# Twenty-four tiles fetched by rows on SyncE, eight on ScalarE, and twelve selected tiles in place of eighteen

## The diff under test

SyncE fetches tiles 64, 115, ..., 625 of each layer by rows, ScalarE four other tiles of each layer: 128 transfers of 1 KB for a tile, each with an address from a register, spread over the tiles before the one that needs it and planned to end twelve tiles ahead. The sixteen addresses of a batch are loaded from a small table that is fetched once and multiplied by VectorE. Each of the two engines has two buffers of 128 x 256. These tiles get no gather on GpSimd. The selected tiles of the first layer become twelve, 28 apart, in place of eighteen, 19 apart.

```diff
--- before.py
+++ after.py
@@ -32,11 +32,11 @@
 CH = 500
 NC = 5
 NG = 16
-SP_TILES = []
-ACT_SPANS = ([], [])
+SP_TILES = [64 + 51 * j for j in range(12)]
+ACT_SPANS = ([(16, 102), (90, 184), (196, 360), (360, 540)], [(24, 150), (138, 262), (410, 500), (488, 585)])
 ACT_TILES = [tile for spans in ACT_SPANS for _, tile in spans]
 ACT_FIRST = (0, len(ACT_SPANS[0]))
-HOT_TILES = [254 + 19 * j for j in range(18)]
+HOT_TILES = [256 + 28 * j for j in range(12)]
 BY_ROWS = set(HOT_TILES) | {l * T + tile for l in range(2) for tile in SP_TILES + [tile for _, tile in ACT_SPANS[l]]}
 ROW_LEAD = 12
 ROW_AT = 16
@@ -262,6 +262,7 @@
         GS8 = ei[:, 0:512].bitcast(U8).rearrange("p (s f) -> p s f", f=4 * D)
         GA = di[:, 0:512].bitcast(F32).rearrange("p (s f) -> p s f", f=256)
         GA8 = di[:, 0:512].bitcast(U8).rearrange("p (s f) -> p s f", f=4 * D)
+        row_at = ei[0:len(SP_TILES) + len(ACT_TILES), 512:640]
         mask = sb("mask", [128, NW], F32)
         df, sf, aq, offf, rowf = lay(hT[:, :, :].rearrange("p k n -> p (k n)"), *[((T,), F32)] * 3, ((NA,), F32), ((NB,), F32))
 
@@ -752,6 +753,9 @@
                 n = l * T + t
                 for u in range((0 if l == 0 else AHEAD) if t == 0 else t + AHEAD - 1, min(T, t + AHEAD)):
                     dve_select(e, l * T + u)
+                if l == 0 and t == 8:
+                    e.wait_ge(s_ix, 16)
+                    e.tensor_scalar(row_at, row_at, 4 * D, None, ALU.mult).then_inc(s_at, 1)
                 if l == 0 and t in X_LOW:
                     dve_low_x(e, X_LOW[t])
                 if l == 0 and t + 3 in HOT_TILES:
@@ -1237,6 +1241,10 @@
             e.dma_start(H1[N:N + 1, :], h1w[0:1, 0, :]).then_inc(s_zrow, 16)
             e.wait_ge(s_zrow, 32)
 
+        def sp_indices(e):
+
+            e.dma_start(row_at, src_rows[0:len(SP_TILES) + len(ACT_TILES), :]).then_inc(s_ix, 16)
+
         def bytes_of(table):
             return table.bitcast(U8).rearrange("(o n) f -> o (n f)", o=1)
 
@@ -1281,6 +1289,7 @@
 
         def sp_layer(e, l):
             if l == 0:
+                sp_indices(e)
                 sp_zero_rows(e)
             for t in range(T + (TAIL if l == 0 else 2)):
                 n = l * T + t
```

## The computation

```python
for l in range(2):                                   # first block
    W = einsum('rb,bio->rio', coeff[l], basis[l])    # 8 edge types
    all_h = einsum('ni,rio->rno', h, W)
    msg = all_h[etype, src] * norm
    h = segment_sum(msg, dst, 2500) + bias[l]        # relu after the first
x = layernorm(x + h)
h = x @ W_in + b_in                                  # second block
for l in range(3):
    h = relu((segment_sum(h[src], dst) / deg) @ W_agg[l] + h @ W_self[l] + b_hid[l])
x = layernorm(x + h @ W_out + b_out)
```

## The kernel as it stood

| what | before |
|---|---|
| median of three runs | 1962.13 us (1962.03 to 1964.41) |
| the profiled execution's own time | 1963.25 us |
| its span | 1961.4 us |
| TensorE matmul busy | 1703.3 us (87%) |
| GpSimd busy | 1276.4 us (65%) |
| VectorE busy | 1228.8 us (63%) |
| ScalarE busy | 495.1 us (25%) |
| DMA, mean | 114 GB/s |

### One profiled run, no edit

How to read it: one execution, slowest core, us unless ns; L and a number is a source line. 1 busy time by engine, 2 the same in 40 slices (tenths; PEclk the granted TensorE clock), 3 DMA queues, 4 the chain that set the end, 5 groups by cost and what they waited for, 6 DMA issues and landing times.

```text
span 1961.4 us, 32300 instructions
## 1 busy us (share of the span) xinstructions
PE 1703.3 (87%) x10003; PEld 1418.7 (72%) x10003; DVE 1228.8 (63%) x4083; ACT 495.1 (25%) x1040; POOL 1276.4 (65%) x1307
## 2 busy tenths in 40 slices
PE   5687788988889888888889988999998889999997
PEld 4665576777777776776777777778777777777775
DVE  8978767787677677676677764454554454322344
ACT  2012121211121112122232225444112212533332
POOL 7777777777777777777777777777777775000011
PEclk9999999999999999999999999999999999999999
DMA  7334453444344334444444445554444442210011
GB/s 265 105 110 119 128 155 110 116 110 111 109 114 112 109 111 115 116 134 127 126 138 120 132 133 161 159 149 136 124 118 122 124 130 80 77 50 0 10 41 46
DMA packets 148682, 223.13 MB, mean 114 GB/s; under 512 B 79261, under 2 KB 104508, under 8 KB 148508
## 3 DMA queue, kind: packets, MB, share of 16 engines
q0 software_dynamic: 61152, 166.68, 30.1%
q1 hardware_dynamic: 51260, 40.65, 7.1%
q10 hardware_dynamic: 36096, 13.70, 2.6%
HBM read 203.66 MB, written 17.27 MB: 113 GB/s over the span
## 4 chain that ended last, share of the span: by engine, by line
PE 58%; DMA 24%; POOL 8%; issue 4%; DVE 4%; ACT 0%; DVEq 0%; ACTq 0%; POOLq 0%
PE bank L1163 21%; DMA RY<-in_x,si 12%; DMA RY<-H,si 12%; PE bank L1005 10%; PE bank L1426 9%; POOL RY L390 8%; PE bank L725 3%; PE bank L1055 2%; PE bank L988 2%; PE bank L1392 2%; PE bank L1436 2%; PE bank L1498 1%; PE bank L1070 1%; PE bank L1122 1%; DVE RY L669 1%
## 5 line engine op out<-in xcount | busy, mean ns | idle before, releaser
L1163 PE MATMUL bank<-RY 128*128 128x128 f32 x5088 | 735.1, 287 | 195.0 <-DMA RY<-in_x,si 108.7
L1163 PEld LDWEIGHTS bank<-RY 128*128 128x128 f32 x5088 | 660.3, 196 | 277.6 <-DMA RY<-in_x,si 133.2
L390 POOL DMA_INDIRECT RY<-in_x,si x627 | 639.4, 1020 | 194.6 <-issue 144.1
L390 POOL DMA_INDIRECT RY<-H,si x630 | 599.6, 952 | 191.9 <-issue 141.6
L669 DVE TENSOR_SCALAR RY<-iot,c,wgt 128x128 f32<-128x128 f32 x1290 | 449.3, 359 | 317.1 <-PE bank L1163 315.3
L834 ACT CAST RY<-bank 128x320 uint8<-128x320 f32 x215 | 91.1, 424 | 557.4 <-PE bank L988 533.7
L1426 PE MATMUL bank<-Ar,hs 125*128 125x500 f32 x800 | 203.9, 405 | 0.0
L661 DVE TENSOR_TENSOR RY<-RY,bank 128x256 f32 x430 | 178.9, 416 | 38.3 <-issue 25.8
L547 DVE TENSOR_SCALAR RY<-iotN,bcol 128x320 bf16<-128x320 f16 x645 | 202.4, 314 | 0.0
L1005 PE MATMUL bank<-RX,RY 128*128 128x256 f32 x704 | 185.9, 393 | 7.6 <-issue 3.8
L1487 POOL TENSOR_TENSOR x1b<-x1b,bo 125x256 f32<-125x256 f32 x20 | 14.9, 744 | 272.8 <-DMA x1b<-X 272.8
(11 more groups left out here) (159 smaller groups left out, 1535.1 us busy)
## 6 DMA issues: line engine op xcount, KB each, us to landing
RY<-H,si POOLq DMA_INDIRECT x630, 2.8
RY<-in_x,si POOLq DMA_INDIRECT x627, 2.8
Ad<-RY ACTq DMA_DIRECT2D x215, 40.0 KB
A<-Ad SPq DMA_DIRECT2D x22, 312.5 KB, 4.0
D<-Ad SPq DMA_DIRECT2D x14, 305.2 KB
RX<-in_basis ACTq DMA_DIRECT2D x2, 2048.0 KB, 22.7
AhG<-Ad SPq DMA_DIRECT2D x6, 610.4 KB
H<-RY SPq DMA_DIRECT2D x23, 128.0 KB
```

Of the source, the lines that this page charges most:

```text
L390: e.indirect_dma_start(G[0:k, slot, :], None, table, bass.IndirectOffsetOnAxis(ap=index[0:k, t:t + 1], axis=0)).then_inc(s_land[slot], 16)
L1163: mm = e.matmul(bank[2 + wg % 3][:, c * 128:(c + 1) * 128], rows, S[0:k, n % NSS, :], start=(i == 0 and not ahead), stop=(i == TA - 1))
```

## Measured

New time over old: 0.9822, so faster.

The changed kernel takes 1928.11 us (median of 8 runs, 1923.36 to 1931.26), the kernel before 1962.12 us (8 runs, 1961.12 to 1964.87). The ratio is 0.9822, with a 95% interval of 0.9808 to 0.9836: 34 us faster. The profiled execution took 1925.74 us.

A forecast was written before the change was run, and what follows sets the result against it. GpSimd's gathers were taken to bound both layers of the message sum. From 1962.12 us, 32 us for fewer gathers and 14 us for fewer selections save 46 us, 4 us are taken back: 1920 us, range 1909 to 1942.

The forecast's parts named there:

- The main cause of the gain: GpSimd's queue in both layers: 32 tiles taken away, six given back, 26 gathers fewer at 1.25 us, 32 us saved.
- the matmuls which TensorE drops with the six selections: TensorE, message sum: 6 x 20 matmuls of 0.39 us dropped, counted as no gain since TensorE isn't last there.
- The stretches: Gathers beside VectorE's selection matrices: six selections fewer save six times 2.4 us, 14 us.
- what is given back: Second layer: TensorE goes from 93% to about 96% busy and now and then holds the gathers, 4 us lost.
- work off the path: Row fetches on the queues of SyncE and ScalarE: added work, with no time charged to the kernel.
- The saving of the prediction: Message sum of both layers: 32 us from fewer gathers plus 14 us from fewer selections, 46 us.
- The row itself: SyncE's and ScalarE's queues: 0.34 us a row, 43 us for a tile's 128, address loads unpriced; SyncE has 64 us.
- The way to the slower side: SyncE: over 0.5 us a row, some 8 us behind a tile, TensorE waits at 24 tiles, near 2060 us; slower 0.10.

## Review

### Why the prediction was right in sum, and where it missed

The forecast was 1920 us (1909 to 1942) with 0.87 for faster; 1928.11 us was measured, 34 us faster than 1962.12 us. In what follows a gather is one indirect transfer of GpSimd; they follow each other every 1.25 us, 0.95 us busy and 0.30 us between. A stretch is what a gather takes beyond 0.95 us, a hold what the gap before one takes beyond 0.30 us.

**The main cause of the gain, 26 gathers fewer at 1.25 us, was right.** GpSimd's gathers run almost without a break through both layers and set their length. The change takes 26 of 1272 away, 32.5 us. With 13.2 us of stretches less, 0.8 us of others more and 8.5 us of holds more this adds up to 36.4 us; in the profiled executions the last gather started 35.85 us earlier. With the 32 tiles by rows alone and the eighteen selected tiles kept, the kernel took 1932.73 us against 1964.35 us before beside it: nearly the whole gain. The prediction also said that the matmuls which TensorE drops with the six selections give nothing by themselves, and that was right: with twelve selected tiles and no tile by rows, 120 matmuls fewer, the kernel took 1960.89 us against the same 1964.35 us.

**The stretches were mis-sized in the single one.** The prediction took 2.4 us for each gather that VectorE's selection blocks, from one row that was among the longest. The eighteen stretches sum to 35.3 us, 1.96 us each, so six fewer are 11.8 us, not 14; that the twelve that stay came out a little shorter (1.84 us each) made it 13.2 us.

**The step that failed is the one on what is given back.** The prediction took 4 us back because the fuller second layer would push TensorE from 93% to 96%, so that it would hold the gathers now and then, and it put the row fetches down as work off the path, at nothing. The holds of the gathers grew by 8.5 us, and neither cause was TensorE's load: with the row transfers left out, and again with them in place but the twenty loads for the node degrees moved to ScalarE's queue, TensorE was 92 to 93% busy between 1250 and 1350 us and held no gather in the second layer. The holds came from how the rows are brought in:

- 2.65 us (and 0.16 us just behind) because VectorE waited 6.80 us for the small table of row numbers, in a stretch where it is full. With VectorE's multiplication of that table at tile 16 in place of tile 8 this hold was gone. The kernel took 1925.23 us, which by itself isn't clear of the changed kernel's time; the trace shows it.
- 5.3 us because SyncE, full with rows at 0.45 to 0.50 us each, issued the degree loads late; ScalarE, which converts what they bring, waited 65.6 us for them, and TensorE for ScalarE. With these loads on ScalarE's queue and all rows kept, the waits were 1.7 us, the hold was gone and the kernel took 1922.14 us.
- The rest, 0.3 us, lies where the second layer's gathers wait for the first layer's result (1.8 us in place of 1.5 us).

The saving of the prediction, 46 us, was within about 1 us of what the trace shows; what is given back was 4.5 us too low. That it came this close is luck, as the 4 us stood for a cause that held nothing.

**The row itself was priced too low, and it didn't matter.** The prediction took 0.34 us a row, 43 us a tile, from ScalarE's stores, which also have an address from a register, and left the address loads without a price. A row alone took 0.23 us, but with its share of the address loads 0.41 us, which is 52 us a tile, and SyncE has 64 us for a tile.

**The way to the slower side had the right place and the wrong victim.** The prediction feared that a row costs SyncE over 0.5 us, so that the tiles come late, TensorE waits for them and the kernel ends near 2060 us. (Its terms give a little more: 24 tiles at 8 us, less a lead of 15 us in each layer, are 162 us on 1920 us.) TensorE waited 0.2 us in all for rows. Where SyncE did run out of time, it was another load behind the rows in its order that was late.

Open stays how far the 8 us between the runs of the changed kernel (1923 to 1931 us; before: 1961 to 1965 us) come from these holds being longer in some executions. The two variants without the second hold (the degree loads on ScalarE's queue; no row transfers) spread over 2.1 and 2.5 us in four runs each, which fits, but only one execution of each was profiled.

### What to carry to other kernels

Price work that moves to an idle queue in two ways: what it costs, and who stands behind it in that queue's order; an engine that spends 80% of its time on row transfers (52 of 64 us here) leaves no room where it also has loads that others wait for. A one-time helper, such as a small table that an engine must wait for, belongs at a point of the order where it has surely landed, above all when that engine is full. When a stretch repeats, take the mean of all its occurrences from the timeline, not the one row that caught the eye.

### What the runs showed of the hardware

- A transfer of one 1 KB row with an address from a register held SyncE's queue 0.228 us and ScalarE's 0.235 us (medians); a load of sixteen addresses took 1.25 us on SyncE; together a row took 0.41 us of SyncE.
- The row right behind a large load in the same queue held it longer: 0.54 to 1.83 us behind loads of 305 KB, in most places over 1.1 us, 5.1 us behind one of 610 KB, up to 7.8 us behind the loads of x in the first layer. With a 305 KB load every 17 or 18 rows a row took 0.45 to 0.50 us on average in place of 0.41 us.
- 4096 more transfers of 1 KB left the pitch of the gathers at 1.25 us, and by the medians cost the kernel about 6 us in all. With twenty other loads moved to ScalarE's queue the kernel had the same 1922.14 us with the rows as without them.
- A gather of GpSimd that starts beside a comparison of two SBUF tensors on VectorE hardly advances until the comparison is over: 2.06 us of stretch for 2.20 us of overlap, and in all twelve cases an end about 0.8 us behind VectorE's. A gather already under way when the comparison starts isn't stretched (0.95 us at 422.13 us, beside VectorE from 422.76 us), and VectorE isn't slowed.
- Twelve matmuls of 128x128 by 128x128 (f32) took 2.93 us where the granted clock was low (0.53 from 60 to 70 us) and 1.60 us where it had recovered. As TensorE waited for VectorE in either case, a new group started every 3.7 us and the low clock cost nothing there.
